# The upper lanes of the sign rows are shifted by GpSimd in place of a transfer

### What does this kernel compute?

```python
def _gn(v, G=16, eps=1e-5):                       # x: (16, 32, 256, 256) float32
    g = v.reshape(B_, G, C_ // G, H_, W_)
    return ((g - mean(g, (2, 3, 4))) / jnp.sqrt(var(g, (2, 3, 4)) + eps)).reshape(v.shape)

# layer 0: Hartley transform, 64 x 64 modes mixed over channels, inverse transform
X = dht2d(_gn(x)); Xr = flip_periodic(X)          # dht2d: h = X.real - X.imag of fft2
x_even, x_odd = (Xc + Xrc) * 0.5, (Xc - Xrc) * 0.5   # Xc, Xrc: the middle 64 x 64 modes
total = jnp.einsum('bixy,ioxy->boxy', x_even, kernel) + jnp.einsum('bixy,ioxy->boxy', x_odd, kernel_rev)
x = x + dht2d(jnp.pad(total, ...), is_inverse=True) + bias

# layer 1: 3 x 3 convolution of signs with sign weights
xb = sign(_gn(x)); wb = jnp.sign(jnp.sign(w) + 0.01)
out = lax.conv_general_dilated(xb, wb, window_strides=(1, 1), padding=((1, 1), (1, 1)), ...)
inv = gamma / jnp.sqrt(running_var + EPS)
x = x + jax.nn.relu(out * inv[None, :, None, None] + (beta - running_mean * inv)[None, :, None, None])
```

### What was edited?

`raise_rows` moves from SyncE, where it was one transfer per chunk (two in each fourth chunk), to GpSimd, where it is one addition of a zero tile `flat` per chunk (two where the ring wraps). It moves 256 columns of each row; the two border columns are zero in `split` from the start. One counter, `raised`, takes the place of four. On GpSimd the rows of chunk k-1 are raised ahead of the spreading at chunk 4; the spreading waits until they are done, and the rows after it wait for the spreading.

```diff
--- before.py
+++ after.py
@@ -822,6 +822,8 @@
         root = sb("root", [128, 1])
         half_r = sb("half_r", [128, 1])
         nothing = sb("nothing", [128, 32], F16)
+        flat = sb("flat", [128, W], BF16)
+        flat_set = sem("flat_set")
         tmp = sb("tmp", [128, 1])
         shift = sb("bn_shift", [128, 1])
         of_group = sb("of_group", [128, G])
@@ -842,7 +844,7 @@
         x_in = [sem(f"xb_in{k}") for k in range(CHUNKS)]
         out_done = [sem(f"out_done{k}") for k in range(CHUNKS)]
         dft_h, z_hi, z_lo, z_spread = sem("inv_dft_h"), sem("zrow_hi"), sem("zrow_lo"), sem("z_spread")
-        copied, raised = sem("copied"), [sem(f"raised{i}") for i in range(RING)]
+        copied, raised = sem("copied"), sem("raised")
         dft_w, y_done, signed = sem("inv_dft_w"), sem("y_done"), sem("signed")
         conv_done, relu_done, o_done = sem("conv_done"), sem("relu_done"), sem("o_done")
         PC = CB // 2
@@ -882,16 +884,6 @@
                             at = 64 * ((part + l) % 2)
                             sp.dma_start(z_raw[at:at + 64, i, part, :, :].rearrange("p c m -> p (c m)"), zfreq[2 * j + i, of, l, :]).then_inc(z_in[i], 16)
 
-                def raise_rows(j, i, k):
-
-                    at = (k % RING) * CB
-                    fit = CB - 1 if at + CB == RING * CB else CB
-                    sp.wait_ge(signed, chunks_before(j, i, k) + 1)
-                    sp.dma_start(split[64:128, at + 1:at + 1 + fit, :].rearrange("p n w -> p (n w)"),
-                                 whole[64:128, at:at + fit, :].rearrange("p n w -> p (n w)")).then_inc(raised[k % RING], 16)
-                    if fit < CB and k + 1 < CHUNKS:
-                        sp.dma_start(split[64:128, 0, :], whole[64:128, at + fit, :]).then_inc(raised[k % RING], 16)
-
                 def load_x(j, i, k, wait):
                     if wait:
                         sp.wait_ge(out_done[k], 64 * (2 * j + i))
@@ -900,8 +892,6 @@
 
                 def step(at, there):
 
-                    if there(1):
-                        raise_rows(*at(1))
                     if there(0):
                         j, i, k = at(0)
                         first = not there(CHUNKS)
@@ -940,18 +930,38 @@
                                                 z_raw[:, i, part, :, of:of + 32].rearrange("p s c m -> p (s c) m"),
                                                 nothing[:, :].unsqueeze(1).to_broadcast((128, m * C, 32)), ALU.add).then_inc(z_spread, 1)
 
+                def raise_rows(j, i, k):
+
+                    n = chunks_before(j, i, k)
+                    at = (k % RING) * CB
+                    fit = CB - 1 if at + CB == RING * CB else CB
+                    pool.wait_ge(signed, n + 1)
+                    if k == 4 and not (isinstance(j, int) and j == JOBS - 1):
+                        pool.wait_ge(z_spread, 3 * (2 * j + i + 2))
+                    ins = nc.gpsimd.tensor_tensor(split[64:128, at + 1:at + 1 + fit, 1:1 + W], whole[64:128, at:at + fit, 1:1 + W],
+                                                  flat[64:128, :].unsqueeze(1).to_broadcast((64, fit, W)), ALU.add)
+                    if fit < CB and k + 1 < CHUNKS:
+                        ins = nc.gpsimd.tensor_tensor(split[64:128, 0, 1:1 + W], whole[64:128, at + fit, 1:1 + W], flat[64:128, :], ALU.add)
+                    ins.then_inc(raised, 1)
+
                 def step(at, there):
+                    if there(1):
+                        raise_rows(*at(1))
                     if there(0):
                         j, i, k = at(0)
                         if k == 4 and not (isinstance(j, int) and j == JOBS - 1):
+                            pool.wait_ge(raised, chunks_before(j, i, k))
                             spread(j + 1, i, wait=True)
 
+                nc.gpsimd.memset(flat[:, :], 0.0).then_inc(flat_set, 1)
                 nc.gpsimd.memset(nothing[:, :], 0.0).then_inc(rooted, 1)
                 pool.wait_ge(rooted, 1)
+                pool.wait_ge(flat_set, 1)
                 pool.wait_ge(setup, 6)
                 nc.gpsimd.tensor_tensor(root[:, :], tmp[:, :], half_r[:, :], ALU.pow).then_inc(rooted, 1)
                 pool.wait_ge(rooted, 2)
                 spread(0, 1, False)
+                pool.wait_ge(z_spread, 3)
                 run(pool, step)
 
             @block.vector
@@ -1145,8 +1155,7 @@
                 def conv(j, i, k, q, first):
 
                     if q == 0:
-                        turns = 2 * (2 * j + i) + k // RING + 1
-                        pe.wait_ge(raised[k % RING], 16 * turns if k % RING < RING - 1 else 16 * turns + 16 * (2 * j + i + 1))
+                        pe.wait_ge(raised, chunks_before(j, i, k) + 1)
                         pe.wait_ge(copied, chunks_before(j, i, k) + 1)
                     elif k + 1 < CHUNKS:
                         pe.wait_ge(copied, chunks_before(j, i, k) + 2)
```

### Where does the old version spend its time?

The page is one execution under the profiler, slowest core; times in us unless marked ns, Lnnn a source line. Parts: engine busy times, 40 slices in busy tenths (PEclk is TensorE's granted clock), DMA queues, the critical chain, the costliest instruction groups (busy, mean ns, idle before and its releaser), DMA issues. The chain is left out here.

```text
span 2188.0 us, 63281 instructions
## 1 busy us (share of the span) xinstructions
PE 1469.5 (67%) x25430; PEld 1060.6 (48%) x25430; DVE 1758.8 (80%) x2753; ACT 1300.1 (59%) x1187; POOL 742.2 (34%) x308
## 2 busy tenths in 40 slices
PE   0046666656565665444876888788787888878885
PEld 0036655656565665434874444444444444434442
DVE  7699988989898994111238999899898989989986
ACT  1477767777777774001224666566566667656765
POOL 0078877878787884000002101111110111121000
PEclk9987776777778777555788999999999989999988
DMA  7976656556565655887239999999999999999999
GB/s 310 364 240 194 213 186 205 179 191 206 176 204 189 204 179 199 238 284 251 78 127 176 297 326 312 305 294 323 280 328 287 332 297 302 313 278 325 323 315 281
DMA packets 423347, 552.99 MB, mean 253 GB/s; under 512 B 34720, under 2 KB 331808, under 8 KB 420000
## 3 DMA queue, kind: packets, MB, share of 16 engines
q1 hardware_dynamic: 278688, 405.61, 61.8%
q10 hardware_dynamic: 144384, 143.31, 20.8%
HBM read 346.56 MB, written 168.96 MB: 236 GB/s over the span
## 5 line engine op out<-in xcount | busy, mean ns | idle before, releaser
L428 POOL TENSOR_TENSOR g_lo<-x_or_w,g_hi 128x2048 f16<-128x2048 f32 x128 | 519.5, 4080 | 1.0 <-ACT g_hi L461 1.0
L1169 PE MATMUL c_ps<-whole,taps 128*32 128x512 bf16 x3120 | 417.8, 398 | 109.5 <-DMA split<-whole 97.6
L1169 PE MATMUL c_ps<-split,taps 128*32 128x512 bf16 (+2 forms) x3168 | 418.5, 392 | 0.0
L1030 DVE SCALAR_TENSOR_TENSOR y<-w_ps,out_scale,y 128x512 f32<-128x512 f32 x512 | 359.2, 739 | 68.8 <-PE w_ps L1141 59.0
L939 POOL TENSOR_TENSOR zin<-z_raw,nothing 128x1024 f16<-128x1024 f16 (+1 forms) x45 | 147.2, 3299 | 725.9 <-DMA z_raw<-zfreq 725.9
L1082 ACT ACTIVATE whole<-y,cut_now 128x2048 bf16<-128x2048 f32 x128 | 256.6, 2005 | 215.9 <-DVE y L1030 142.0
L1088 ACT ACTIVATE act_out<-c_ps,bn_shift,inv 128x1024 f32<-128x1024 f32 x256 | 306.0, 1196 | 120.8 <-PE c_ps L1169 78.9
L1037 DVE SCALAR_TENSOR_TENSOR y<-act_out,cols,y 128x1024 f32<-128x1024 f32 x256 | 340.1, 1329 | 26.1 <-ACT act_out L1088 18.3
L1141 PE MATMUL w_ps<-iw,zrow 128*128 128x256 f16 (+1 forms) x2048 | 294.2, 285 | 44.7 <-issue 29.5
L523 PE MATMUL y_ps<-bh,g_hi 128*128 128x68 f16 x4096 | 296.8, 224 | 38.9 <-issue 23.9
L340 DVE BATCH_NORM_STATS2 st<-x_or_w 128x6 f32<-128x512 f32 x512 | 309.6, 677 | 10.8 <-DMA x_or_w<-x 10.5
(11 more groups left out here) (78 smaller groups left out, 1832.2 us busy)
## 6 DMA issues: line engine op xcount, KB each, us to landing
x_or_w<-x SPq DMA_DIRECT2D x128, 1024.0 KB, 5.4
y<-x SPq DMA_DIRECT2D x512, 256.0 KB, 6.9
out<-y ACTq DMA_DIRECT2D x512, 256.0 KB, 7.1
x_or_w<-w_pairs SPq DMA_DIRECT2D x64, 512.0 KB, 7.4
split<-whole SPq DMA_DIRECT2D x96, 258.0 KB, 8.1
s<-spec SPq DMA_DIRECT2D x64, 260.0 KB, 4.6
wt<-w SPq DMA_DIRECT2D x8, 2048.0 KB, 22.8
w_pairs<-w_piece SPq DMA_DIRECT2D x16, 1024.0 KB, 4.1
```

What stands on the lines that cost most here:

```text
L428: nc.gpsimd.tensor_tensor(g_lo[:, k % 2, half_of(h), :], xin[:, k, half_of(h), :], g_hi[:, k % 2, half_of(h), :], ALU.subtract).then_inc(l ...
L1030: nc.vector.scalar_tensor_tensor(out=s, in0=w_ps[q % 2][:, :, :], scalar=out_scale[:, :], in1=s, op0=ALU.mult, op1=ALU.add).then_inc(y_don ...
L1169: ins = nc.tensor.matmul(c_ps[q][32 * r:32 * r + 32, to:to + m, :], taps[lanes, r, kx, :], tile[lanes, b:b + m, kx:kx + W], start=kx == 0, ...
```

### What were the times without the change?

| | |
|---|---|
| Median time | 2192.3 us |
| Profiled execution: its time, and its span in the trace | 2189.97 us, 2188.0 us |
| Mean granted TensorE clock, as a share of full speed | 0.847 |
| TensorE (PE) busy | 1469.5 us, 67% |
| VectorE (DVE) busy | 1758.8 us, 80% |
| ScalarE (ACT) busy | 1300.1 us, 59% |
| GpSimd (POOL) busy | 742.2 us, 34% |
| TensorE idle before `c_ps` at L1169, put down to the transfer `split<-whole` | 97.6 us |
| Transfer `split<-whole`: size, median from issue to landing | 258 KB, 8.1 us |
| Inverse stage, 1500 to 1700 us: TensorE, VectorE, ScalarE, GpSimd busy | 159.73, 177.31, 127.79, 37.03 us |
| The same stretch: mean share of the transfer engines, and rate | 1.08, 303 GB/s |

### What was predicted before the run?

The prediction took VectorE to set the pace where the change acts, so only what reaches VectorE counts. From 2192.3 us it took 30 (stage) and 10 (drain), added 14 for stretched copies: 2166 us, range 2115 to 2255.

### What happened to the run time?

The kernel now needs 8.1% more time.

The changed kernel takes 2369.4 us (median of 4 runs, 2364.14 to 2372.83) against 2192.5 us (median of 4, 2186.76 to 2197.13): ratio 1.081, 95% interval 1.078 to 1.084. The profiled execution has a span of 2368.5 us, before 2188.0 us.

A forecast was written before the change was run, and what follows sets the result against it.

The forecast's parts named there:

- VectorE sets the pace, 6.98 us a chunk: In the changed stage, VectorE's work runs back to back, 6.98 us from copy to copy, 55.8 us an image.
- The removed transfer gives 40 us: Dropping the row-raising transfer saves 30 us over the stage, from VectorE's waits for TensorE, and about 10 in the drain.
- An addition takes 3.90 us and GpSimd has room: On GpSimd, 2048 elements a chunk take 3.90 us: 31 us an image beside 10.3 us of spreading, within 60 us.
- It ends ahead of the copy, so most copies stay clear; around the spreading 14 us come back: Rows are raised 0.6 us ahead of VectorE's copy; GpSimd's backlog meets half a copy more per image, 1.8 us each.
- The slow case that the prediction did price: GpSimd's addition, slower or started late, runs into VectorE's copy in half of 128 chunks: 115 us for 40 gained, 2267 us.

### Why was the prediction wrong?

The prediction was 2166 us, faster than the 2192 us of before; the kernel took 2369.4 us.

**The main cause.** While GpSimd adds, that is, shifts the upper lanes, VectorE's `finish` cannot run; this is the instruction that adds the convolution's result to `y`, two per chunk. `finish` takes both inputs from SBUF (`act_out` and `y`), and where it starts during an addition it ends about 1.08 us after that addition. In the steady part the addition starts 1.05 us ahead of one of the chunk's two `finish` instructions and lasts 3.76 us, so that one takes 3.78 us in place of 1.27. VectorE already paced the stage, so its chunk went from 6.98 to 9.47 us. Over the kernel `finish` grew by 232.9 us and VectorE's copies of the lower lanes by 26.6 us, its busy time as a whole by 254.6 us; 74.1 us of that went into former idle time, and 180.5 us came out in the span. With the additions untouched and only the ReLU's result kept in PSUM, so that `finish` has one input in SBUF, the kernel took 2165.7 us: without the hold 203.7 us came back, and no `finish` between 1300 and 2100 us took over 1.29 us. With the additions left out (and that part of the convolution with them) it took 2146.7 us.

The Trainium skill, SBUF — State Buffer, "Who interferes with whom", says that a VectorE instruction with two SBUF inputs contends with a GpSimd instruction that reads SBUF and not with one that only writes it, and that the loser is blocked for the other's whole instruction. The runs agree: 3.78 us under an addition, 1.29 us under a fill of GpSimd (2196.9 us with one fill per chunk beside the transfer), and 1.28 us under an addition once one input lay in PSUM.

**"VectorE sets the pace, 6.98 us a chunk"** was right, and it is why the loss was so large.

**"The removed transfer gives 40 us"** (30 of VectorE's waits, 10 at the end of the kernel, where no further chunk hides a transfer) held: with neither transfer nor additions the kernel took 43.8 us less than before. VectorE's wait for TensorE before `add_x` fell from 59.0 to 29.8 us. That the total came so near is in part luck, since in the same kernel `finish` took 28.0 us more and the copies 16.6 us less, which the sum did not have.

**"An addition takes 3.90 us and GpSimd has room"** held for most: it took 3.75 us where nothing held it, 3.32 us for 1792 elements, though the rows start at an odd element. The mean of those of 2048 elements was 4.33 us between 1300 and 2280 us, as some were held by VectorE; GpSimd still waited 409 us there for ScalarE's signs.

**"It ends ahead of the copy, so most copies stay clear; around the spreading 14 us come back"** (the spreading is GpSimd's copying of the next image's modes, once per image) held in kind: the addition that ended at 1618.00 was 3.46 us ahead of the copy and the median copy stayed at 0.68 us, but the copies grew by 26.6 us in all, not by 14.

**The step that failed** was to look only at the copy as the instruction that GpSimd could stretch. Between the end of the signs and the copy, VectorE has two `add_x`, a `finish`, `z_low` (which prepares the rows of the inverse transform) and two `add_x` again; of these only `finish` has two SBUF inputs, and an addition placed clear of the copy was placed on it. The trace of before had the sign of it: the longest `finish` between 1300 and 2100 us took 4414 ns against a median of 1275 ns, and one took 1.67 us during a spreading (GpSimd was busy with it from 1629.67 to 1639.92 us), while the pair of `add_x` after it kept its 1.39 us. The first row gives shortest, median and longest in ns, the others are VectorE's timeline:

```profile
L1037 DVE SCALAR_TENSOR_TENSOR y<-act_out,cols,y x202: 1267/1275/4414, 1300.5 to 2098.5; 128x1024 f32<-128x1024 f32 x101
...
1636.41 1.67 DVE L1037 SCALAR_TENSOR_TENSOR y<-act_out,cols,y 128x1024 f32<-128x1024 f32 x1
...
1639.14 1.39 DVE L1030 SCALAR_TENSOR_TENSOR y<-w_ps,out_scale,y 128x512 f32<-128x512 f32 x2
```

The missing term is one hold per chunk, 128 x 2.5 = 320 us at most by the steady chunks; in `finish` 232.9 us of it were measured, where the sum put only 14 us, and those on the copy. The slow case that the prediction did price (115 us, for half of the copies) went wrong in the same way: it named the copy, not `finish`.

**Rivals.** The new order of counters and spreading is not the cause: with the transfer kept and an addition beside it, on which no other engine waits, the kernel took 2417.7 us; and with the new counter and order kept but the additions left out, it took 2146.7 us, less than before. Nor is it a lower rate that both engines share: with the same addition cut into pieces of two rows it took 2249.9 us, since `finish` then waits for a piece of 1.1 us only (mean 1614 ns in place of 2239). It stayed above the 2190.5 us of before because the pieces wait for `finish` in turn and GpSimd, busy for 733.56 of 800 us, became the pace. TensorE's granted clock fell from 0.96 to 0.89 between 1500 and 1700 us, but VectorE waited for TensorE only 12.1 us in 980 us, so that fall does not make the loss.

### What carries over to other kernels?

Before work moves to GpSimd, go through every VectorE instruction that can overlap it, and not only the fast copies: here the one with two SBUF inputs was held for as long as a GpSimd instruction that reads SBUF ran, and the addition as it stood in the schedule met it in most chunks. If VectorE sets the pace, price one hold per overlap (the rest of the GpSimd instruction), and look first in the old trace at what such VectorE instructions do while GpSimd is busy: shortest, median and longest tell it (1267, 1275 and 4414 ns here). If the move is wanted all the same, let one input of the VectorE instruction stay in PSUM; here that turned 1.081 into 0.989 of the time before. Its price is that the matmuls then wait for VectorE to free the PSUM tile (101.5 us in 800 us), which did not set the pace in this kernel.

### What did the runs show of the hardware?

- The hold works both ways: GpSimd's one-row additions (256 elements, one per image) took 1615 ns in the mean after the change and 640 ns once `finish` read PSUM; with the addition cut into pieces of at most 512 elements, a piece took 1103 ns in the median and 1578 ns in the mean.
- GpSimd's fill of 64 lanes x 2048 bf16 took 1.80 us, its addition of zero over the same elements 3.75 us.
- `z_low` and `add_x`, with one input in PSUM and one in SBUF, kept 1.21 us and 0.735 us under additions of GpSimd; the longest `add_x` between 1300 and 2280 us after the change took 0.752 us.
- VectorE's copy of bf16 rows was held as well, with one input only: 0.68 us in the median, 3.71 us for one that met the spreading, and 2.70 us at most after the change.
